# Row statistics of six chunks taken at once in the routing block of a gated cross-attention kernel

## Chip, cores and metric

The kernel runs on one core of a Trainium2 chip. The metric is the device time of one execution in microseconds, as the median of several runs. Engines are named PE (TensorE), DVE (VectorE), ACT (ScalarE), POOL (GpSimd) and SP (SyncE); PEld is PE's weight load. L859 is line 859 of the kernel before.

## The reference, cut to what matters

Four residual blocks work on x of 4 x 1024 rows of 256 columns: cross-attention to a context of 64 rows, a mixture of experts, self-attention with the context as prefix, and a quantised projection. The change touches the second block:

```python
x = x + tanh(g_ffn[0]) * moe(layernorm(x))

def layernorm(x, eps=1e-5):
    return (x - mean(x)) / sqrt(var(x) + eps)

def moe(xt):                                  # 4096 rows of 256
    scores = sigmoid(xt @ gate_w.T)           # 16 experts
    _, idx = top_k(scores + gate_b, 4)
    w = take_along_axis(scores, idx)
    w = 2.5 * w / sum(w)
    y = sum over the 4 chosen experts e of w_e * (silu(xt @ w1_e.T) * (xt @ w3_e.T)) @ w2_e.T
    return y + (silu(xt @ w1_s.T) * (xt @ w3_s.T)) @ w2_s.T      # one shared expert
```

## The kernel before

x stays in SBUF (`x_sb`) for the whole kernel. The rows are worked on in 8 chunks of 512 (`CHUNKS = 8`), each of 4 tiles of 128 rows (`TC = 4`). The mixture block has two stages. The routing stage goes through the chunks 0 to 7: it normalises the rows, computes the gate, chooses 4 experts for each row, works out the row's place in each expert's region of a DRAM buffer (`expert_rows`), sends the row there four times, and runs the shared expert. The group stage then reads the sent rows back in 58 groups of 384 rows with transposing DMAs (L828), multiplies them with the group's expert, and stores the results.

Each engine has its own program, written out by hand in order; semaphores tie them together.

DVE, in the routing stage: `statistics(0)`, `normalised(0)`, `statistics(1)`, `normalised(1)`, and then for each chunk c the body `choose(c)`, `statistics(c+2)`, `hidden(c)`, `slots(c)`, `hidden_low(c)`, `normalised(c+2)`, `add_shared(c)`. `statistics` takes four bn_stats (L926), four bn_aggr (L930) and an addition of eps (L933), which counts up `s_var`. `normalised` waits for `s_rstd` (the inverse root, from POOL), scales four tiles (L940), waits for ACT's half-precision copy of them (L870), and subtracts it (L945). `choose` (L950 to L983) picks the experts. `hidden` (L989) multiplies the shared expert's halves. `slots` (L999 to L1009) waits for the ranks from PE, and its last instruction, L1009, counts up `s_slot`, for which POOL waits. `hidden_low` is L994, and `add_shared` (L1014) waits for the shared expert's result from PE.

POOL, for each chunk: waits for `s_slot`, then issues 16 indirect DMAs (L859, "sends"), each of 128 rows of 1 KB. After the first 8 of them it computes the inverse roots of the chunk after next by a power operation on 128 x 4 values (`rstd_of(c+2)`, L842). In chunk 6, which has no such chunk left, it runs instead a power operation whose result nobody reads (L855) and waits for its end (`s_break`); chunk 7 has neither.

```python
for j in range(TC):
    if j == TC // 2 and c + 2 < CHUNKS:
        rstd_of(c + 2)
    elif j == TC // 2 and c + 1 < CHUNKS:
        nc.gpsimd.tensor_tensor(pause4[:], half[:], half[:], ALU.pow).then_inc(s_break, 1)
        pool.wait_ge(s_break, 1)
```

ACT, for each chunk: the SiLU of the shared expert (L886), a half-precision copy of its product (L888), two copies of the next chunk's transposed rows from PSUM (L877) and their gate's tanh (L879), and the half-precision copy of the rows of chunk c+2 (L870). From chunk 4 on that last copy first waits until the sends of the chunk four before have landed, since four row buffers are in use.

PE, for each chunk: the shared expert's gate and up products (L1146), the ranks (L1168 to L1176), transposes (L1121) and gate products (L1133) of the next chunk, and the shared expert's down products (L1156).

After the last `slots`, DVE computes `tables()`: first the end of each expert's rows, then the group tables. When the first is there, SP and ACT each issue 8 plain DMAs of 384 KB that fill the space behind the rows of each expert with zeros (`fill_tail`, L805). SP then waits for the group tables, for the landing of all 128 sends and of all 16 fills, and issues the transposing DMAs of the group stage (L828), by which PE begins its groups.

Of the kernel before, what the change touches and what calls it, by code (L numbers as in the profile page):

```python
# [25 lines left out]
ALU = mybir.AluOpType  # L26
AX = mybir.AxisListType
F32, F16, BF16 = mybir.dt.float32, mybir.dt.float16, mybir.dt.bfloat16
# [4 lines left out]
P = 128  # L33
B, L, D = 4, 1024, 256
# [5 lines left out]
TC = CH // P  # L40
# [99 lines left out]
def flamingo(nc, x, ctxT, mask, g_xattn, g_ffn, wqT0, wkT0, wvT0, woT0, gwT, gb, w13T, w2T, w13sT, w2sT,  # L140
# [8 lines left out]
    with ExitStack() as ctx:  # L149
        def sb(name, shape, dt):  # L150
            return ctx.enter_context(nc.sbuf_tensor(name, shape, dt))
# [6 lines left out]
        small = sb("small", [P, 6656], F32)  # L158
        at = {}

        def view(region, name, shape, dt):

            size = 1
            for s in shape[1:]:
                size *= s
            words = size * mybir.dt.size(dt) // 4
            off = at.get(region.name, 0)
            at[region.name] = off + words
            assert off + words <= region.shape[1], (name, off + words)
            v = region[0:shape[0], off:off + words]  # L170
            if dt != F32:
                v = v.bitcast(dt)
            if len(shape) > 2:
                names = "abcd"[:len(shape) - 1]
                v = v.rearrange(f"p ({' '.join(names)}) -> p {' '.join(names)}",
                                **dict(zip(names[1:], shape[2:])))
            return v
# [17 lines left out]
        half = sb("half", [P, TC], F32)  # L195
# [4 lines left out]
        mv = sb("mv", [P, TC, 2], F32)  # L200
        ve = sb("ve", [P, TC], F32)
        rstd = sb("rstd", [P, TC], F32)
        xn = sb("xn", [P, TC, D], F32)

        def tile_of(t):
            return x_sb[:, bass.ds(t, 1), :].rearrange("p a d -> p (a d)")
# [82 lines left out]
        with ExitStack() as sc:  # L289
            def sem(name):  # L290
                return sc.enter_context(nc.semaphore("p_" + name))
# [5 lines left out]
            @block.sync  # L297
            def _(sp):
                for dst, src in ((ctxT_sb, ctxT), (wkT_sb, wkT0), (wvT_sb, wvT0)):
                    sp.dma_start(dst, src.rearrange("(k p) n -> p k n", p=P)).then_inc(s_ctx, 16)  # L300
                sp.dma_start(mrow[0:1, :], mask.rearrange("b s -> (b s)").unsqueeze(0)).then_inc(s_mask, 16)
                for dst, src in ((wqT_sb, wqT0), (woT_sb, woT0), (wf_sb[:], wf)):
                    sp.dma_start(dst, src.rearrange("(k p) n -> p k n", p=P)).then_inc(s_in, 16)
                sp.wait_ge(s_in, 3 * 16)
# [107 lines left out]
        with ExitStack() as sc:  # L412
# [6 lines left out]
            CHUNKS, OF_ACT, OF_DVE = 2 * B, 14, 2  # L419
# [4 lines left out]
            s_var, s_rstd, s_xn = sem("var"), sem("rstd"), sem("xn")  # L424
# [341 lines left out]
        expert_tab = view(small, "expert_tab", [P, GROUPS], I32)  # L766
        start_tab = view(small, "start_tab", [P, GROUPS], I32)
        tail_tab = view(small, "tail_tab", [P, E], I32)
        assert at["small"] <= small_consts, (at["small"], small_consts)

        def halves(t, b):

            return t[:, b, :, 0:D].bitcast(F16).rearrange("p j (s n) -> p j s n", s=2)
# [4 lines left out]
        with ExitStack() as sc:  # L778
# [3 lines left out]
            s_var, s_rstd, s_xn, s_hi, s_lo = sem("var"), sem("rstd"), sem("xn"), sem("rows_high"), sem("rows_low")  # L782
# [7 lines left out]
            s_tail, s_break = sem("tails"), sem("break")  # L790
# [6 lines left out]
            CHUNKS = 2 * B  # L797
# [40 lines left out]
            @block.gpsimd  # L838
            def _(pool):
                def rstd_of(c):  # L840
                    pool.wait_ge(s_var, c + 1)
                    nc.gpsimd.tensor_tensor(rstd[:], ve[:], half[:], ALU.pow).then_inc(s_rstd, 1)  # L842

                rstd_of(0)
                nc.gpsimd.memset(fill[:], 0.0).then_inc(s_const, 1)
                nc.gpsimd.memset(counts[:, 0, :], 0.0).then_inc(s_const, 1)
                rstd_of(1)
                for c in range(CHUNKS):
                    b = c % ROW_BUFS
                    pool.wait_ge(s_slot, c + 1)  # L850
                    for j in range(TC):
                        if j == TC // 2 and c + 2 < CHUNKS:
                            rstd_of(c + 2)
                        elif j == TC // 2 and c + 1 < CHUNKS:
                            nc.gpsimd.tensor_tensor(pause4[:], half[:], half[:], ALU.pow).then_inc(s_break, 1)  # L855
                            pool.wait_ge(s_break, 1)
                        for r in range(TOPK):
                            at_ = j * TOPK + r
                            nc.gpsimd.indirect_dma_start(  # L859
                                out=xs, out_offset=bass.IndirectOffsetOnAxis(ap=sloti[:, b, at_:at_ + 1], axis=0),  # L860
                                in_=rows[:, b, j, :], in_offset=None).then_inc(s_sent[b], 16)
# [51 lines left out]
            def _(dve):  # L913
                norm_order, pick_order = Order(dve, s_norm, 0), Order(dve, s_pick, 0)
# [9 lines left out]
                def statistics(c):  # L924
                    for j in range(TC):
                        ins = nc.vector.bn_stats(stats[:, j, :], tile_of(c * TC + j))  # L926
                    norm_order.mark(ins)
                    norm_order.wait()
                    for j in range(TC):
                        ins = nc.vector.bn_aggr(mv[:, j, :], stats[:, j, :])  # L930
                    norm_order.mark(ins)
                    norm_order.wait()
                    nc.vector.tensor_scalar(ve[:], mv[:, :, 1], 1e-5, None, ALU.add).then_inc(s_var, 1)  # L933

                def normalised(c):
                    dve.wait_ge(s_rstd, c + 1)
                    if c:
                        dve.wait_ge(s_lo, c)
                    for j in range(TC):
                        ins = nc.vector.tensor_scalar(xn[:, j, :], tile_of(c * TC + j), mv[:, j, 0:1], rstd[:, j:j + 1],  # L940
                                                      ALU.subtract, ALU.mult)
                    ins.then_inc(s_xn, 1)
                    dve.wait_ge(s_hi, c + 1)
                    h2 = halves(rows, c % ROW_BUFS)
                    nc.vector.tensor_tensor(h2[:, :, 1, :], xn[:], h2[:, :, 0, :], ALU.subtract).then_inc(s_lo, 1)  # L945
# [41 lines left out]
                def hidden(c):  # L987
                    dve.wait_ge(s_silu, c + 1)
                    nc.vector.scalar_tensor_tensor(out=h_buf[:], in0=ps[:, 5, :], scalar=1.0 / WS, in1=s_buf[:],  # L989
                                                   op0=ALU.mult, op1=ALU.mult).then_inc(s_h, 1)  # L990

                def hidden_low(c):
                    dve.wait_ge(s_hh, c + 1)
                    nc.vector.tensor_tensor(hl[:], h_buf[:], hh[:], ALU.subtract).then_inc(s_hl, 1)  # L994
# [16 lines left out]
                def add_shared(c):  # L1011
                    dve.wait_ge(s_y, c + 1)
                    xt = x_sb[:, c * TC:(c + 1) * TC, :].rearrange("p t d -> p (t d)")
                    nc.vector.scalar_tensor_tensor(out=xt, in0=ps[:, 6:8, :].rearrange("p a n -> p (a n)"), scalar=tgs[:, 0:1],  # L1014
                                                   in1=xt, op0=ALU.mult, op1=ALU.add).then_inc(s_added, 1)
# [47 lines left out]
                EARLY = 4  # L1063
                for c in range(CHUNKS):
                    choose(c)
                    if c + 2 < CHUNKS:
                        statistics(c + 2)
                    hidden(c)
                    slots(c)
                    hidden_low(c)  # L1070
                    if c + 2 < CHUNKS:
                        normalised(c + 2)
                    if c + 1 == CHUNKS:
                        pick_order.wait()
                        tables()
                        for early in range(EARLY):
                            homes(early)
                    add_shared(c)
# [207 lines left out]
        with ExitStack() as sc:  # L1286
            def sem(name):
# [5 lines left out]
            order = [(c, n, "act" if n[0] == "v" else "dve") for c in range(2 * B) for n in  # L1293
                     [f"x{k}{c % 2}" for k in range(KH)] + list(SPLITS[c % 2]) + [f"v{i}" for i in VALUES[c % 2]]]
            turn = {(c, n): i for i, (c, n, _) in enumerate(order)}
            N_ACT, N_SPLIT = len(VT), len(QN + KN)

# [13 lines left out]
            s_var, s_rstd, s_xn = sem("var"), sem("rstd"), sem("xn")  # L1311
# [641 lines left out]
        with ExitStack() as sc:  # L1953
# [7 lines left out]
            CHUNKS = 2 * B  # L1961
# [5 lines left out]
            s_var, s_rstd, s_xn = sem("var"), sem("rstd"), sem("xn")  # L1967
# [245 lines left out]
```

## Time and profile before

| what | time, us |
|---|---|
| median of 3 runs | 1525.58 (1525.09 to 1527.82) |
| span of the profiled execution | 1543.6 |
| routing stage, from the first send to the end of the last one, in the profile | 266.9 to 455.8 |
| from there to the first transposing DMA | 455.8 to 468.9 |
| group stage | 468.9 to 659.8 |

The profiled execution's own time is its span; the profile has no other time for it, and it is 18.0 us longer than the median of the runs. Times of rows are microseconds from the start of that span. "Idle before" is the time an engine stood still before an instruction, with what ended it.

### The profile page before, as it was taken

The numbers are of one execution on the slowest core, as the hardware profiler recorded it, in microseconds if no ns is written. First come the engines' busy times: TensorE is split into PE (matmuls) and PEld (weight loads), VectorE is DVE, ScalarE is ACT, GpSimd is POOL, SyncE is SP. The second block draws the span as 40 slices with busy tenths as digits, with TensorE's granted clock in tenths as the row PEclk, the third lists the DMA queues.
The fourth block names the chain that finished last, engine by engine and source line by source line (L and its number), as shares of the span: only waits on it lengthen the run. The fifth ranks groups of instructions, "written<-read, shape, count | busy, mean of one in ns | idle before, by whom it ended". The sixth has DMA issues, their size and how long they took to land. (4 is left out here: it accounts for less than half of the span.)

```text
span 1543.6 us, 23798 instructions
## 1 busy us (share of the span) xinstructions
PE 1113.8 (72%) x8155; PEld 569.9 (37%) x8155; DVE 1014.9 (66%) x1856; ACT 637.1 (41%) x1280; POOL 486.5 (32%) x539
## 2 busy tenths in 40 slices
PE   3799985342407999805465568999999999998757
PEld 2355553121204666502232323333333333331646
DVE  4899985455453766525556387888888888870665
ACT  0455553111102333201122207777677767775430
POOL 1243341767760000078777061111111111111110
PEclk7999997656657999956767759999999999995988
DMA  6001100222259999943656431111211121100003
GB/s 204 22 21 42 41 1 14 89 85 86 91 200 214 250 258 259 244 122 89 210 182 196 143 101 40 55 38 39 59 54 38 39 59 53 38 2 1 1 0 109
DMA packets 183649, 146.24 MB, mean 95 GB/s; under 512 B 102638, under 2 KB 160494, under 8 KB 183546
## 3 DMA queue, kind: packets, MB, share of 16 engines
q1 hardware_dynamic: 162570, 102.61, 25.3%
q0 software_dynamic: 12288, 33.57, 6.7%
q10 hardware_dynamic: 8688, 8.66, 1.7%
q8 instruction: 68, 1.11, 0.3%
q14 instruction: 35, 0.29, 0.1%
HBM read 53.11 MB, written 68.55 MB: 79 GB/s over the span
## 5 line engine op out<-in xcount | busy, mean ns | idle before, releaser
L1782 DVE TENSOR_REDUCE small<-ps 128x2 f32<-128x960 f32 (+6 forms) x384 | 379.0, 1040 | 56.8 <-PE ps L1837 56.5
L1761 ACT ACTIVATE region<-ps 128x512 f32<-128x512 f32 (+5 forms) x768 | 343.1, 532 | 110.0 <-PE ps L1851 108.6
L1732 POOL TENSOR_SCALAR_AFFINE_SELECT region<-region 128x512 f32<-128x512 f32 (+2 forms) x160 | 87.7, 548 | 427.4 <-ACT region L1761 427.4
L1851 PE MATMUL ps<-region 50*128 50x512 f16 (+5 forms) x896 | 198.6, 332 | 26.7 <-ACT region L1761 23.7
L1927 PE MATMUL ps<-region 128*32 128x512 f32 (+5 forms) x1792 | 192.9, 504 | 2.0 <-POOL region L1732 1.5
L1200 PE MATMUL ps<-region 128*128 128x384 f16 x696 | 125.2, 331 | 38.8 <-DMA region<-expert_rows 38.0
L859 POOL DMA_INDIRECT expert_rows<-region,small x128 | 130.6, 1020 | 65.1 <-issue 36.6
L1837 PE MATMUL ps<-region 48*128 48x480 f16 (+6 forms) x896 | 141.4, 333 | 13.5 <-DVE small L1782 11.3
L1365 POOL DMA_INDIRECT region<-result_rows,home x128 | 133.5, 1043 | 38.0 <-issue 36.8
L1851 PEld LDWEIGHTS ps<-region 50*128 50x128 f16 (+1 forms) x896 | 54.2, 95 | 211.3 <-ACT region L1761 195.6
L1200 PEld LDWEIGHTS ps<-region 128*128 x696 | 67.6, 99 | 83.5 <-issue 45.5
L474 POOL TENSOR_TENSOR region<-region,small 128x1024 f32<-128x1024 f32 x32 | 61.0, 1917 | 118.4 <-DVE small L585 118.4
L1523 PE MATMUL ps<-region 128*128 128x512 f16 (+1 forms) x240 | 62.7, 435 | 42.0 <-DVE region L1462 32.8
L1436 DVE SCALAR_TENSOR_TENSOR x_sb<-region,weights,x_sb 128x256 f32<-128x256 f32 x128 | 52.1, 477 | 52.4 <-DMA region<-result_rows,home 52.4
L1082 DVE SCALAR_TENSOR_TENSOR region<-ps,region 128x384 f32<-128x384 f32 x58 | 32.3, 558 | 74.4 <-ACT region L902 74.3
L1832 PE MATMUL ps<-small 64*128 64x128 bf16 (+1 forms) x768 | 68.8, 245 | 17.0 <-POOL small L1713 11.9
L902 ACT ACTIVATE region<-ps 128x384 f32<-128x384 f32 x58 | 28.5, 491 | 122.2 <-PE ps L1200 122.2
L1213 PE MATMUL ps<-region 128*128 x522 | 67.4, 275 | 2.5 <-DVE region L1094 2.5
L1837 PEld LDWEIGHTS ps<-region 48*128 48x128 f16 x896 | 49.1, 97 | 51.3 <-DVE small L1782 47.2
L653 PE MATMUL ps<-region,small 128*128 128x512 f32 x128 | 65.4, 592 | 0.0
L1353 POOL MEMSET small<- 128x1 f32 x1 | 0.1, 101 | 204.0 <-POOLq L778 204.0
L1094 DVE COPY region<-ps 128x768 f32<-128x768 f32 x58 | 55.0, 947 | 3.4 <-PE ps L1213 3.4
(237 smaller groups left out, 1693.3 us busy)
## 6 DMA issues: line engine op xcount, KB each, us to landing
result_rows<-region SPq DMA_DIRECT2D x58, 384.0 KB, 4.1
region<-v_parts SPq DMA_DIRECT2D x16, 576.0 KB, 4.1
v_parts<-region SPq DMA_DIRECT2D x14, 576.0 KB
region<-k_parts SPq DMA_DIRECT2D x96, 68.0 KB, 2.2
region<-q_parts SPq DMA_DIRECT2D x96, 64.0 KB, 2.1
k_parts<-region SPq DMA_DIRECT2D x16, 272.0 KB
x_sb<-in_x ACTq DMA_DIRECT2D x8, 512.0 KB, 9.1
region<-in_w13T SPq DMA_DIRECT2D x16, 256.0 KB, 3.0
```

Of the source, the lines that this page charges most:

```text
L653: ins = nc.tensor.matmul(o, qT[:, m, j * P:(j + 1) * P], kbd[:, m, bass.ds(b, 1), :].rearrange("p a n -> p (a n)"), start=False, stop=True)
L859: nc.gpsimd.indirect_dma_start(out=xs, out_offset=bass.IndirectOffsetOnAxis(ap=sloti[:, b, at_:at_ + 1], axis=0), in_=rows[:, b, j, :], in ...
L1200: ins = nc.tensor.matmul(ps[:, 2 * (g % DEEP) + half_, 0:GROUP], w, xgT[:, g % G_BUFS, part, kh, :], start=n == 0, stop=n == 5)
L1213: ins = nc.tensor.matmul(ps[:, 6 + j // 2, (j % 2) * D:(j % 2 + 1) * D], (hgh, hgl)[part][:, g % DEEP, j * P:(j + 1) * P], flat((w2h, w2l) ...
L1365: nc.gpsimd.indirect_dma_start(out=yg[c % 2][:, j, r, :], out_offset=None, in_=ys, in_offset=bass.IndirectOffsetOnAxis(ap=home[:, c, at_:a ...
L1732: nc.gpsimd.affine_select(out=t, in_=t, compare_op=ALU.is_ge, fill=0.0, base=r0, pattern=[[0, G], [1, w]], channel_multiplier=-1).then_inc ...
L1761: nc.scalar.activation(dst, src, ACT.Exp, scale=SCALE).then_inc(s_exp, 1)
L1782: nc.vector.tensor_reduce(nmp[:, qt, :, p0:p0 + np_, place], s_pair(n + first)[:, :, 0:np_ * nk] .rearrange("p e (h k) -> p e h k", h=np_) ...
L1832: nc.tensor.matmul(o, mask_id[rows[half], part, :], mask_dg[rows[half], part, 0:np_, :], start=part == 0, stop=False, skip_group_check=True)
L1837: ins = nc.tensor.matmul(banks[half][:, p * nk:(p + 1) * nk], q_of(r, v)[:, p0 + p, qt * P:(qt + 1) * P], k_of(r, v)[:, p0 + p, k0:k0 + nk ...
L1851: ins = nc.tensor.matmul(o, k_of(rr, tbuf)[:, pair, kt * P:kt * P + rows], q_of(rr, tbuf)[:, pair, q0:q0 + nq], start=True, stop=True)
L1927: ins = nc.tensor.matmul(ps[32 * h:32 * h + 32, O_BANK, q0 - hf * CH:q0 - hf * CH + nq], vg[0:rows, buf, (kt * G + h) * 32:(kt * G + h + 1 ...
```

## The change

The row statistics of the chunks 2 to 7 are no longer taken chunk by chunk, two chunks ahead. DVE takes them all at once, 24 tiles, after `hidden_low(0)`, and POOL computes all their inverse roots in one power operation on 128 x 24 values in the middle of the sends of chunk 0. In the chunks 1 to 5, where the power operation of the chunk after next stood among the sends, there is now the same pause as in chunk 6. `normalised` reads the means and inverse roots of the chunks 2 to 7 from the new tables.

```diff
+        REST = 2 * B - 2
+        stats_rest = view(small, "stats_rest", [P, REST * TC, 6], F32)
+        mv_rest = view(small, "mv_rest", [P, REST * TC, 2], F32)
+        ve_rest = view(small, "ve_rest", [P, REST * TC], F32)
+        rstd_rest = view(small, "rstd_rest", [P, REST * TC], F32)
...
                     for j in range(TC):
-                        if j == TC // 2 and c + 2 < CHUNKS:
-                            rstd_of(c + 2)
+                        if j == TC // 2 and c == 0:
+                            pool.wait_ge(s_var, 3)
+                            nc.gpsimd.tensor_tensor(rstd_rest[:], ve_rest[:], half[:, 0:1].to_broadcast([P, REST * TC]),
+                                                    ALU.pow).then_inc(s_rstd, 1)
                         elif j == TC // 2 and c + 1 < CHUNKS:
                             nc.gpsimd.tensor_tensor(pause4[:], half[:], half[:], ALU.pow).then_inc(s_break, 1)
-                            pool.wait_ge(s_break, 1)
+                            pool.wait_ge(s_break, c)
...
+                def statistics_rest():
+                    for t in range(REST * TC):
+                        ins = nc.vector.bn_stats(stats_rest[:, t, :], tile_of(2 * TC + t))
+                    norm_order.mark(ins)
+                    norm_order.wait()
+                    for t in range(REST * TC):
+                        ins = nc.vector.bn_aggr(mv_rest[:, t, :], stats_rest[:, t, :])
+                    norm_order.mark(ins)
+                    norm_order.wait()
+                    nc.vector.tensor_scalar(ve_rest[:], mv_rest[:, :, 1], 1e-5, None, ALU.add).then_inc(s_var, 1)
+
                 def normalised(c):
-                    dve.wait_ge(s_rstd, c + 1)
+                    dve.wait_ge(s_rstd, min(c, 2) + 1)
                     if c:
                         dve.wait_ge(s_lo, c)
                     for j in range(TC):
-                        ins = nc.vector.tensor_scalar(xn[:, j, :], tile_of(c * TC + j), mv[:, j, 0:1], rstd[:, j:j + 1],
+                        if c < 2:
+                            mean, scale = mv[:, j, 0:1], rstd[:, j:j + 1]
+                        else:
+                            t = (c - 2) * TC + j
+                            mean, scale = mv_rest[:, t, 0:1], rstd_rest[:, t:t + 1]
+                        ins = nc.vector.tensor_scalar(xn[:, j, :], tile_of(c * TC + j), mean, scale,
                                                       ALU.subtract, ALU.mult)
...
                     choose(c)
-                    if c + 2 < CHUNKS:
-                        statistics(c + 2)
                     hidden(c)
                     slots(c)
                     hidden_low(c)
+                    if c == 0:
+                        statistics_rest()
                     if c + 2 < CHUNKS:
                         normalised(c + 2)
```

## Rows read from the trace of the kernel before

**Rows 1.** Busy time by stretch: us, each engine's busy time (instructions), clock, DMA share, GB/s

```profile
266.90:455.80 188.90, 62.48 (x480) 38.86 (x480) 90.62 (x327) 27.73 (x40) 137.89 (x135) 0.64 0.29 103
...
468.90:659.80 190.90, 176.34 (x1218) 118.86 (x1218) 115.22 (x190) 58.80 (x116) 0.02 (x1) 0.96 1.06 240
```

**Rows 2.** POOL's groups of instructions: busy us, mean ns of one, idle before and what ended it

```profile
L859 POOL DMA_INDIRECT expert_rows<-region,small x128 | 130.6, 1020 | 65.1 <-issue 36.6 <-DVE small L1009 28.2 <-POOL small L855 0.3
...
L474 POOL TENSOR_TENSOR region<-region,small 128x1024 f32<-128x1024 f32 x32 | 61.0, 1917 | 118.4 <-DVE small L585 118.4
...
L842 POOL TENSOR_TENSOR rstd<-ve,half 128x4 f32<-128x4 f32 x8 | 8.3, 1035 | 21.4 <-DVE ve L933 21.3
...
L855 POOL TENSOR_TENSOR small<-half 128x4 f32<-128x4 f32 x1 | 1.0, 1041 | 0.0
```

**Rows 3.** Timeline of chunk 0: start, us, engine, line, operation, idle before in brackets

```profile
262.63 1.40 DVE L926 BATCH_NORM_STATS2 stats<-x_sb 128x6 f32<-128x256 f32 x4
264.06 0.38 DVE L930 BATCH_NORM_AGGREGATE mv<-stats 128x2 f32<-128x6 f32 x4
...
264.56 0.68 DVE L989 SCALAR_TENSOR_TENSOR region<-ps,region 128x512 f32<-128x512 f32 x1
...
266.48 0.68 DVE L994 TENSOR_TENSOR region<-region 128x512 f16<-128x512 f32 x1
266.89 1.45 POOL L859 DMA_INDIRECT expert_rows<-region,small  x1 [14.27 <-DVE small L1009]
...
277.24 1.05 POOL L842 TENSOR_TENSOR rstd<-ve,half 128x4 f32<-128x4 f32 x1
278.33 1.60 DVE L940 TENSOR_SCALAR xn<-x_sb,mv,rstd 128x256 f32<-128x256 f32 x4 [11.17 <-POOL rstd L842]
```

**Rows 4.** Timeline from the middle of chunk 4 to chunk 5

```profile
376.23 1.04 POOL L842 TENSOR_TENSOR rstd<-ve,half 128x4 f32<-128x4 f32 x1
377.31 1.42 DVE L940 TENSOR_SCALAR xn<-x_sb,mv,rstd 128x256 f32<-128x256 f32 x4 [10.82 <-POOL rstd L842]
...
379.91 1.23 DVE L945 TENSOR_TENSOR region<-xn,region 128x1024 f16<-128x1024 f32 x1 [1.18 <-ACT region L870]
380.21 1.76 POOL L859 DMA_INDIRECT expert_rows<-region,small  x1 [0.31 <-issue]
...
390.90 1.15 POOL L859 DMA_INDIRECT expert_rows<-region,small  x1 [2.57 <-DVE small L1009]
```

**Rows 5.** Timeline: first sends of chunks 1, 6 and 7, and the last send

```profile
292.12 1.15 POOL L859 DMA_INDIRECT expert_rows<-region,small  x1 [3.72 <-DVE small L1009]
...
413.68 1.15 POOL L859 DMA_INDIRECT expert_rows<-region,small  x1 [0.64 <-issue]
...
435.33 0.96 POOL L859 DMA_INDIRECT expert_rows<-region,small  x1 [0.30 <-issue]
...
454.84 0.96 POOL L859 DMA_INDIRECT expert_rows<-region,small  x1 [0.30 <-issue]
```

**Rows 6.** Timeline of PE and DVE from chunk 6 to chunk 7

```profile
416.40 2.72 PE L1156 MATMUL ps<-region 128*128 128x256 f16 x12
...
424.72 1.28 DVE L1014 SCALAR_TENSOR_TENSOR x_sb<-ps,tgs,x_sb 128x1024 f32<-128x1024 f32 x1 [10.72 <-remote]
...
433.29 0.22 DVE L999 TENSOR_TENSOR small<-ps,small 128x64 f32<-128x64 f32 x1 [2.21 <-remote]
...
434.55 0.17 DVE L1009 CAST small<-small 128x16 int32<-128x16 f32 x1
```

**Rows 7.** Timeline of SP's DMA issues between the stages

```profile
438.90 26.76 SPq L805 DMA_DIRECT2D expert_rows<-region  x8
468.91 16.12 SPq L828 DMA_TRANSPOSE region<-expert_rows  x7
```

**Rows 8.** Timeline of the next block: eighth indirect DMA, and its reader on DVE

```profile
672.77 0.95 POOL L1365 DMA_INDIRECT region<-result_rows,home  x1 [0.30 <-issue]
...
675.51 3.26 DVE L1436 SCALAR_TENSOR_TENSOR x_sb<-region,weights,x_sb 128x256 f32<-128x256 f32 x8 [5.76 <-DMA region<-result_rows,home]
```

## The prediction

> **What bounds the kernel now.** I first read the table of busy time by stretch. In the routing stage POOL is the busiest engine (137.9 of 188.9 us, DVE 90.6), and it still stands idle for over a quarter of the time; in the group stage PE is busy 176.3 of 190.9 us, so that stage has a bound of its own and should only begin earlier or later as a whole [rows 1]. Then the groups of POOL: the 128 sends take 130.6 us, and of their 65.1 us of idle time 36.6 are the gap of 0.30 us that the engine leaves after each send anyway. What is left are 28.2 us in which POOL waits for DVE's last slot instruction, L1009 [rows 2]. 14.3 of these lie before the first send and are the stage's start; 3.7 lie before chunk 1, and the other 10.2 before the chunks 2 to 5, 2.57 each; before chunk 6 it is 0.64, which the view books as gap [rows 3 to 5].
>
> The timeline says why DVE is late. In the middle of a chunk POOL computes the inverse roots, behind eight sends in its own order; DVE has stood still for 10.8 us when they come. Then `normalised`, `add_shared`, the next `choose`, `statistics` and `slots` follow, and the next chunk's first send comes at 390.90, 13.6 us after DVE went on at 377.31 [rows 4]. POOL's remaining eight sends last some 11 us of that. POOL waits for DVE, which waited for POOL: a loop through both, 24.3 us a chunk from chunk 1 to chunk 6 ((413.68 - 292.12) / 5) [rows 5].
>
> The end of the stage is a second matter. The last send ends at 455.80 [rows 5], yet the group stage's first transposing DMA is issued at 468.91; SP is still issuing the fills until 465.66 [rows 7]. They begin only after the last L1009, at 434.72 [rows 6]: from there to 468.91 are 34.2 us. So slots and fills set the group stage's start now, and the sends are 13 us early.
>
> **The change part by part.** *Start of chunk 0.* `statistics(2)` goes from before `hidden(0)`: 264.56 - 262.63 = 1.93 us [rows 3]. ACT's SiLU, for which `hidden(0)` waits, is ready by then but for about 0.1 us, so I count 1.8: the first send at 265.1, the middle of chunk 0 at 275.4 instead of 277.24.
>
> *Statistics of six chunks.* Per tile a bn_stats takes 1.40 / 4 = 0.35 and a bn_aggr 0.38 / 4 = 0.095 us [rows 3]: 24 tiles make 8.4 + 2.3, and with the addition some 10.9 us. They begin after `hidden_low(0)`, at 267.16 - 1.8 = 265.4, and end at 276.3. POOL therefore waits 1 us in the middle of chunk 0, with eight sends behind it, and starts the power operation at 276.4. The statistics themselves are hidden behind the first eight sends but for that; without these sends they would cost all 10.9 us.
>
> *The power operation.* 128 x 4 values take 1.04 us; no row has 24 columns. POOL's operation on 128 x 1024 of another kind takes 1.92 us [rows 2], so its columns can be nearly free: the lower bound is 1.04. The upper one is six times as much, 6.2. A power is work per value, unlike a product, but some of the 1.04 must be the instruction's own; I take the middle, 3.6. (GPSIMD Engine Reference of the Trainium skill, section 3.1, gives 2.6 cycles per element for an operation with two inputs: an estimate of 0.04 us for 20 more columns at 1.2 GHz, by which the gain would be 2.5 us more; no run here shows it for a power.) `normalised(2)` then starts at about 280.0 instead of 278.33, 1.7 late. `statistics(3)` no longer stands before the slots of chunk 1, 1.93 early. Chunk 1 begins on POOL at 291.9 instead of 292.12. POOL itself would be ready for it at 290.1 (280.0 and the 10.1 us from the power's end to chunk 1, less its wait of 3.7).
>
> *Chunks 1 to 6.* DVE no longer waits for POOL in the middle, so the loop is cut. Six power operations of 1.04 leave POOL's order and six pauses of 1.04 stand there (one of them already did), so POOL's busy time stays [rows 2]. The pause's extra wait is about 0.1 us each. Chunk 6 shows a chunk with a pause and without idle time: 435.33 - 413.68 = 21.65 us [rows 5]. The chunks 1 to 5, their waits taken out but for the gap, took (121.56 - 10.2 - 0.64 + 5 x 0.30) / 5 = 22.4; the surplus is a send of 1.76 us that lies beside DVE's L945, where the others take 0.96 [rows 4, 5]. I take 22.0: six chunks make 132.0, chunk 7 begins at 423.9 instead of 435.33, and its sends end 20.5 us later, at 444.4. The bounds are 442.3 and 446.8 for the chunks alone, and 2.6 us on each side for the power operation.
>
> On that surplus a rule of the Trainium skill can be weighed: "SBUF — State Buffer", section "Who interferes with whom", says that a DVE instruction with two inputs in SBUF contends with a POOL instruction that reads SBUF. The long send beside L945 agrees with it, but many other sends lie beside DVE's work and show 0.96. By the rule each chunk would take 22.4, since no idle time is left into which L945 could fall: the sends would end at 446.8.
>
> *The fills.* How early are the slots of chunk 7? Without waits for POOL DVE's loop is 13.6 - 1.9 + 0.7 (`hidden_low`), 12.4 us [rows 3, 4]. But chunk 6 shows another figure. There `normalised` is gone already, and still the slots of chunk 7 come 21.3 us after those of chunk 6 (413.4 to 434.72). PE's down products end at 419.12, and DVE, waiting for nothing else, goes on with L1014 at 424.72; L999 starts at 433.29, 2.2 us of idle time before it with no releaser at hand [rows 6]. Signals from PE are late there, for a reason that the trace doesn't name, and chunk 6 is the one chunk like those to come. So the last slots come between 291.6 + 6 x 12.4 = 366 (the four row buffers hold them back somewhat) and 291.6 + 6 x 21.3 = 419.4. With 34.2 us after them the fills allow the group stage at 453.6 at the latest. The sends allow it at 446.9: the end of an indirect DMA to its reader is 1.8 us (673.72 to 675.51) [rows 8], and I add 0.7 for SP. A loop under 20.0 us lets the sends decide.
>
> *The sum.* The group stage begins between 446.9 and 453.6; I take the middle, 450.2, which is 18.7 us earlier than 468.91. What follows waits for nothing but the groups. 1543.6 - 18.7 = 1524.9 in the profiled execution; the runs are 1.2% shorter, so 1525.6 - 18.5 = **1507 us**. With the cheap power operation, chunks of 21.65 and the sends deciding, the gain is 26.7 us (1499); with the dear one and the fills at 21.3 us a chunk 12.7 us (1513).
>
> **The rivals.** *Most of it is not seen.* If the late signals take more than in chunk 6, DVE's loop becomes the stage's bound: at 24 us a chunk the last slots come at 435.6 and the group stage where it is now, 1525. In favour: the new chunks have `normalised`'s 2.6 us and `add_shared` too, with more signals between engines. Against: chunk 6 waits 10.7 us for PE's down products [rows 6], and `normalised` would fit into that wait. A loop of 22.5 would give 8 us, 1517.
>
> *Slower: the pause itself delays the signals.* The late signals stand in the one chunk that has the pause, and the change puts it into all. If the pause is the cause, POOL's idle time doesn't cure it, and the loop is that of chunk 6 with `normalised`'s own time on top, 21.3 + 4.3 (L940 at 377.31 to about 381.6, where L1014 follows) = 25.6 us: the last slots at 291.6 + 153.6 = 445.2, 10.5 us later than now, 1536. It decides from 23.9 us on. Against: the signals are late in chunk 6 before the pause has run, already at 416 to 419, and a wait that POOL's order makes on itself touches no other engine by its words.
>
> *The change opens nothing.* Were the sends not ahead of the fills, only the idle time of POOL would count, and a dear power operation would eat some of it: without any gain at the fills the sum is 455.8 - 444.4 = 11.4 us, 1514. That holds if in the runs without a profiler PE's signals are not late, so that the fills are not 13 us behind there. The 18 us between span and runs speak for something of the kind.
>
> **How the numbers follow.** The likeliest case, POOL's idle time gone and the fills at most as late as in chunk 6, has 0.62: 1499 to 1513 around 1507. Only POOL's own 11 us: 0.16, around 1514. DVE's loop at 22.5 to 24: 0.12, 1517 to 1525. The pause: 0.06, 1536. The rest, 0.04, is divided. The range 1499 to 1517 takes in the first two and part of the third, and leaves 2 in 10. Within 0.2% (3 us, about what a measurement of this kernel can tell from no change: its runs lie 2.7 us apart) falls part of the third case, 0.07; slower 0.08; faster 0.85.
>
> **What would show each step.** One power operation of 128 x 24 near 276, between 1.04 and 6.2 us, with about 1 us of idle time before it. Idle time before the first sends of the chunks 2 to 7 at the gap of 0.30, the last send ending near 444. DVE's L940 of the chunks 3 to 7 no longer released by POOL. The fills begun before 420 and over before the last send lands, SP's first L828 near 450. The prediction is wrong if POOL still waits for L1009 in the later chunks, if the waits marked as late in chunk 6 stand in every chunk and DVE's loop passes 22 us, or if the group stage, started earlier, is longer than its 190.9 us.

## The result, and the profile after

| kernel | median of runs, us | ratio to before [95%] | span of its profile |
|---|---|---|---|
| before, in the same comparison | 1525.58 (1525.09 to 1530.77, 5 runs) | | 1543.6 [rows 1] |
| after | 1514.22 (1508.31 to 1515.86, 5 runs) | 0.9928 [0.9901, 0.9955] | 1513.8 |

The change saves 11.4 us in the runs: faster, since the ratio's interval lies below 1, and inside the range, but 7 us short of the forecast of 1507. The two profiled executions are 29.8 us apart, which the runs don't repeat, so what follows asks first which part of that belongs to the change.

Busy time by stretch, kernel after, columns as in [rows 1]: the routing stage from the first send to the end of the last one, and the group stage.

```profile
266.00:445.90 179.90, 57.47 (x480) 35.55 (x480) 95.06 (x338) 27.62 (x40) 140.85 (x135) 0.63 0.36 128
448.10:636.80 188.70, 174.42 (x1218) 118.29 (x1218) 115.22 (x190) 58.79 (x116) 0.00 (x1) 0.97 1.07 243
```

The routing stage is 9 us shorter, with POOL's busy time up by 3 us; the group stage hardly changed (190.9 us in [rows 1]). POOL's group of sends, and the timeline of POOL, both of the kernel after (L866 is the send, L859 the power operation, L862 the pause, L1032 the last slot instruction):

```profile
L866 POOL DMA_INDIRECT expert_rows<-region,small x128 | 130.4, 1019 | 51.4 <-issue 36.4 <-DVE small L1032 13.2 <-POOL small L862 1.7
```

```profile
266.00 1.45 POOL L866 DMA_INDIRECT expert_rows<-region,small  x1 [12.55 <-DVE small L1032]
...
276.37 4.19 POOL L859 TENSOR_TENSOR small<-small,half 128x24 f32<-128x24 f32 x1
...
292.20 1.15 POOL L866 DMA_INDIRECT expert_rows<-region,small  x1 [0.65 <-DVE small L1032]
...
302.33 1.04 POOL L862 TENSOR_TENSOR small<-half 128x4 f32<-128x4 f32 x1
303.66 1.04 POOL L866 DMA_INDIRECT expert_rows<-region,small  x1 [0.29 <-POOL small L862]
...
307.53 1.91 POOL L866 DMA_INDIRECT expert_rows<-region,small  x1 [0.30 <-issue]
...
425.94 0.96 POOL L866 DMA_INDIRECT expert_rows<-region,small  x1 [0.30 <-issue]
...
444.93 0.96 POOL L866 DMA_INDIRECT expert_rows<-region,small  x1 [0.30 <-issue]
```

The wait for DVE's slots, 28.2 us in [rows 2], is 13.2, of which 12.55 lie before the first send and 0.65 before chunk 1. No later chunk waits for DVE. Single sends of up to 2 us are still there, as in [rows 4].

The timeline of DVE after, and two lines of the waits from 240 to 480 us (engine, what it waited for, us, times, longest):

```profile
266.19 7.93 DVE L944 BATCH_NORM_STATS2 small<-x_sb 128x6 f32<-128x256 f32 x24
274.15 1.69 DVE L948 BATCH_NORM_AGGREGATE small<-small 128x2 f32<-128x6 f32 x24
275.88 0.40 DVE L951 TENSOR_SCALAR small<-small 128x24 f32<-128x24 f32 x1
280.59 1.42 DVE L963 TENSOR_SCALAR xn<-x_sb,small 128x256 f32<-128x256 f32 x4 [4.31 <-POOL small L859]
...
307.38 1.22 DVE L968 TENSOR_TENSOR region<-xn,region 128x1024 f16<-128x1024 f32 x1 [1.33 <-ACT region L877]
...
382.80 0.25 DVE L1032 CAST small<-small 128x16 int32<-128x16 f32 x1
```

```profile
DVE xn L963 <- POOL small L859: 4.3, 1, 4.3
...
ACT region L877 <- DMA expert_rows<-region,small: 17.3, 2, 10.2
```

Behind the first send DVE waits for POOL's roots once, and then runs ahead: its last slots are ready at 382.80, 43 us before chunk 7's first send, though the four row buffers hold it back (the second line of the waits: ACT waits until earlier sends have landed, and DVE waits for ACT's copy). SP's DMA issues after, the fills and the first transposing DMAs, and the first instruction that waits for the end of the group stage:

```profile
384.69 12.30 SPq L810 DMA_DIRECT2D expert_rows<-region  x8
448.15 14.85 SPq L833 DMA_TRANSPOSE region<-expert_rows  x7
```

```profile
636.80 0.10 POOL L1376 MEMSET small<- 128x1 f32 x1 [190.91 <-POOLq L783]
```

The transposing DMAs begin 2.26 us after the last send's end (448.15 - 445.89); in the profile of before it was 13.1 us [rows 5, 7].

### The profile page after: what moved, and what is told of

Read it like the earlier page. It is cut to its first block and busy times, and to the rows that moved or that the text cites. A ratio compares the mean times of both kernels' runs of the same rounds, so it can differ in the third digit from the quotient of the medians.

```text
span 1513.8 us, 23781 instructions
## 1 busy us (share of the span) xinstructions
PE 1106.2 (73%) x8143; PEld 567.0 (37%) x8155; DVE 1013.5 (67%) x1851; ACT 637.0 (42%) x1280; POOL 485.9 (32%) x539
## 3 DMA queue, kind: packets, MB, share of 16 engines
q8 instruction: 68, 1.11, 0.3%
## 5 line engine op out<-in xcount | busy, mean ns | idle before, releaser
L866 POOL DMA_INDIRECT expert_rows<-region,small x128 | 130.4, 1019 | 51.4 <-issue 36.4
L1388 POOL DMA_INDIRECT region<-result_rows,home x128 | 130.4, 1019 | 38.0 <-issue 36.3
L1376 POOL MEMSET small<- 128x1 f32 x1 | 0.1, 99 | 190.9 <-POOLq L783 190.9
L1950 PEld LDWEIGHTS ps<-region 128*32 128x32 f32 (+1 forms) x1792 | 36.0, 109 | 55.4 <-issue 31.3
```

Of the source, the lines that this page charges most:

```text
L866: nc.gpsimd.indirect_dma_start(out=xs, out_offset=bass.IndirectOffsetOnAxis(ap=sloti[:, b, at_:at_ + 1], axis=0), in_=rows[:, b, j, :], in ...
L1388: nc.gpsimd.indirect_dma_start(out=yg[c % 2][:, j, r, :], out_offset=None, in_=ys, in_offset=bass.IndirectOffsetOnAxis(ap=home[:, c, at_:a ...
L1950: ins = nc.tensor.matmul(ps[32 * h:32 * h + 32, O_BANK, q0 - hf * CH:q0 - hf * CH + nq], vg[0:rows, buf, (kt * G + h) * 32:(kt * G + h + 1 ...
```

## The experiments

The theory (A): in an ordinary execution the sends set the start of the group stage in both kernels. The late signals from PE (the waits of [rows 6] that are marked `remote`, which means that no instruction which could release them ended near their end) and the long fills [rows 7] belonged to the one profiled execution of before, and the change is worth what POOL no longer waits. The rival: the slots and fills are late in every execution of before, as in its profile, and the larger gain at the stage is given back later. The kernels ran on two chips, each with runs of before beside them, to which the ratios refer: after again, power by chunk, power of 4 columns and no pause beside a median of 1523.26, the four others beside 1524.65 (the row of after is that of the result). "Stage" is the time from the first send to the end of the last one, in the profile of each.

| kernel | median, us (range, runs) | ratio to before [95%] | stage, us | first transposing DMA |
|---|---|---|---|---|
| before, second profile | 1529.02 (1) | | 188.7 | 458.44 |
| after | 1514.22 (1508.31 to 1515.86, 5) | 0.9928 [0.9901, 0.9955] | 179.9 | 448.15 |
| after, again | 1514.36 (1504.37 to 1519.26, 7) | 0.9934 [0.991, 0.9959] | 179.2 | 446.04 |
| late fills | 1519.25 (1507.09 to 1526.2, 12) | 0.9963 [0.9937, 0.999] | 179.9 | 452.06 |
| power by chunk | 1510.6 (1503.11 to 1518.35, 6) | 0.9918 [0.989, 0.9946] | 179.0 | 446.11 |
| power first | 1511.25 (1505.37 to 1514.01, 6) | 0.9911 [0.9882, 0.994] | 175.1 | 443.42 |
| power of 4 columns | 1509.07 (1508.0 to 1509.62, 5) | 0.9904 [0.989, 0.9918] | 175.8 | 442.94 |
| no pause | 1506.69 (1506.15 to 1507.25, 4) | 0.9888 [0.9871, 0.9905] | 173.8 | 441.59 |
| no pause at all | 1506.94 (1499.78 to 1507.99, 6) | 0.9883 [0.9857, 0.9909] | 173.1 | 438.81 |

Runs of one kernel lie up to 19 us apart, so differences of a few us are read from the stage, not from medians. The first send stands at 263.4 to 267.5 us in these profiles. 1.7 us of that are the change's (POOL waits 12.55 us before it instead of 14.27), and the length of the stage leaves them out.

**Both kernels once more.** No edit: the kernel after,

> The changed kernel once more, with a second profile. If the 11.4 us that the runs gained are POOL's idle time alone (theory A), its time is again about 1514 us and its own profile has no late signals from PE: the group stage's first transposing DMA follows the last send's end by about 2.3 us. If the profile of before showed what its runs do, and the gain at the fills was lost again later (theory B), the group stage or the block behind it is longer here than the 188.7 us and 220.6 us of the first profile by some 7 us in the runs.

and the kernel before.

> The kernel before, profiled a second time. Theory A (the late signals and the 34.2 us from the last slots to the first transposing DMA belong to the one profiled execution): a span near 1522 us, L1009 of chunk 7 near 426, the first transposing DMA at 459 to 462 and so 13 to 16 us later than in the changed kernel, not 20.8. Theory B (every execution has them): 468.9 again, span 1543.

Timelines of the second profile of before: POOL, DVE, and SP's issues.

```profile
413.96 1.15 POOL L859 DMA_INDIRECT expert_rows<-region,small  x1 [0.66 <-DVE small L1009]
...
436.06 1.15 POOL L859 DMA_INDIRECT expert_rows<-region,small  x1 [0.30 <-issue]
...
455.22 0.96 POOL L859 DMA_INDIRECT expert_rows<-region,small  x1 [0.30 <-issue]
```

```profile
418.32 1.28 DVE L1014 SCALAR_TENSOR_TENSOR x_sb<-ps,tgs,x_sb 128x1024 f32<-128x1024 f32 x1 [4.04 <-PE ps L1156]
...
425.90 0.17 DVE L1009 CAST small<-small 128x16 int32<-128x16 f32 x1
```

```profile
427.84 12.41 SPq L805 DMA_DIRECT2D expert_rows<-region  x8
458.44 15.04 SPq L828 DMA_TRANSPOSE region<-expert_rows  x7
```

POOL's stage is that of the first profile (188.7 against 188.9 us; its waits before the chunks 2 to 5 are 2.6 again), but what lies behind differs: L1014 follows PE in chunk 6 without the late signal, the last slots are there at 425.90 instead of 434.55 [rows 6], SP issues the fills in 12.41 instead of 26.76 us [rows 7], and the transposing DMAs begin 2.26 us after the last send. So the sends set the start in this execution, whose span (1527.1 us) is near the runs of before. From 458.44 to 448.15 or 446.04 are 10.3 to 12.4 us, less than the 13 to 16 expected, and about the gain of the runs (11.4 and 8.9). Theory A holds and nothing is given back later: the group stage takes 188.9 us in this profile and 188.7 after, and what follows it 879.8 and 877.0.

**Late fills.** How far are the fills from being on the path? In the kernel after they are held back until the sends of chunk 6 have landed, which is when before has them.

```diff
                 sp.wait_ge(s_tabs, 1)
+                sp.wait_ge(s_sent[2], 2 * TC * TOPK * 16)
                 for e in range(0, E, 2):
...
                 act.wait_ge(s_tabs, 1)
+                act.wait_ge(s_sent[2], 2 * TC * TOPK * 16)
                 for e in range(1, E, 2):
```

> The changed kernel with its fills held back until the sends of chunk 6 have landed, which is about where they lie in the kernel before. Theory A (fills behind the slots of chunk 7 set the group stage's start, and the change took them off the path by letting DVE run ahead): fills from about 425, the first transposing DMA at 425 + 31 = 456 to 459 instead of 446 to 448, so 9 to 12 us slower than the changed kernel, 1524. Rival (the fills are hidden by the sends even there): 1514.

SP's issues with late fills, and POOL's last send:

```profile
427.38 12.44 SPq L810 DMA_DIRECT2D expert_rows<-region  x8
452.06 15.75 SPq L834 DMA_TRANSPOSE region<-expert_rows  x7
```

```profile
443.94 0.96 POOL L867 DMA_INDIRECT expert_rows<-region,small  x1 [0.30 <-issue]
```

Now the fills decide: the first transposing DMA comes 24.7 us after their first issue, 7.2 after the last send's end. They cost 4 to 6 us at the group stage's start, and some 5 in the medians; the expectation was too high, since it reckoned with slower fills. Without late signals before had its fills at 427.84. With the same 24.7 us they would allow the transposing DMAs at about 452.5 (an estimate), 6 us ahead of 458.44. A gain of more than 6 us thus needs earlier fills, and the change brings them, since DVE runs ahead.

**Power by chunk.** Statistics at once, but each chunk's power operation stays in the middle of the sends two chunks before: only `statistics` has left the loop.

```diff
-                        if j == TC // 2 and c == 0:
+                        if j == TC // 2 and c + 2 < CHUNKS:
                             pool.wait_ge(s_var, 3)
-                            nc.gpsimd.tensor_tensor(rstd_rest[:], ve_rest[:], half[:, 0:1].to_broadcast([P, REST * TC]),
-                                                    ALU.pow).then_inc(s_rstd, 1)
+                            nc.gpsimd.tensor_tensor(rstd_rest[:, c * TC:(c + 1) * TC], ve_rest[:, c * TC:(c + 1) * TC],
+                                                    half[:], ALU.pow).then_inc(s_rstd, 1)
...
-                    dve.wait_ge(s_rstd, min(c, 2) + 1)
+                    dve.wait_ge(s_rstd, c + 1)
```

> One part of the change alone: the statistics are taken at once after the slots of chunk 0, but POOL computes the inverse roots chunk by chunk as before, 4 columns in the middle of each chunk, so the loop through POOL and DVE is closed again, only shorter by the 1.93 us of the statistics. Theory A1 (what the loop was too long by is nearly the statistics): POOL waits about 0.65 us before the chunks 2 to 6 instead of 2.57, loses 0.35 x 5 and saves 3.15 of the power operation and 0.1 x 5 of pauses: about 1512 us. Rival A2 (cutting the loop is what counts): POOL waits some 2.5 us before each chunk again, 1522 us.

POOL's timeline of it, the first sends of the chunks 1 and 2:

```profile
287.93 1.15 POOL L866 DMA_INDIRECT expert_rows<-region,small  x1 [0.65 <-DVE small L1032]
...
310.63 1.15 POOL L866 DMA_INDIRECT expert_rows<-region,small  x1 [0.66 <-DVE small L1032]
```

The loop is still closed, and POOL waits 0.66 us a chunk where it waited 2.57 [rows 4]: 1.91 less, the 1.9 us that `statistics` took of it. The stage is as long as after's. Taking the statistics out gives the whole gain; the single power operation cuts the loop for good, and pays for that with its 4.19 us and the pauses.

**Power first.** The other way to cut the loop, in the kernel before: POOL computes the roots of chunk c+2 ahead of its wait for the slots of chunk c. Statistics stay where they were; the pause stays in chunk 6.

```diff
+                    if c + 2 < CHUNKS:
+                        rstd_of(c + 2)
                     pool.wait_ge(s_slot, c + 1)
                     for j in range(TC):
-                        if j == TC // 2 and c + 2 < CHUNKS:
-                            rstd_of(c + 2)
-                        elif j == TC // 2 and c + 1 < CHUNKS:
+                        if j == TC // 2 and c == CHUNKS - 2:
```

> The kernel before with one line moved: POOL computes the inverse roots of chunk c+2 before the sends of chunk c instead of after eight of them; statistics as before, pause in chunk 6 as before. Theory A (POOL's place in the loop is what makes DVE late): DVE gets them 10 us earlier, POOL waits for L1009 no more, sends end near 441, some 3 us earlier than in the changed kernel, since no power of 24 columns stands there: 1511 us. Rival (the statistics must leave the loop): POOL waits 2 us a chunk again and the time is 1520 or more.

POOL's timeline of it, from the last send of chunk 0 to chunk 1:

```profile
286.94 0.96 POOL L859 DMA_INDIRECT expert_rows<-region,small  x1 [0.30 <-issue]
287.91 1.06 POOL L842 TENSOR_TENSOR rstd<-ve,half 128x4 f32<-128x4 f32 x1
289.16 1.04 POOL L859 DMA_INDIRECT expert_rows<-region,small  x1 [0.18 <-issue]
```

No wait over 0.30 us is left between chunks, the stage is 4 to 5 us shorter than after's, and the runs gain 13.4 us on before where after's gain 11.4 and 8.9; the medians' intervals overlap. Neither the gathered statistics nor the operation on 24 columns is needed for the gain: it is enough that POOL's roots don't stand behind eight sends. Power by chunk is the other way: there they still do, and it is enough that the statistics are out of the loop.

**Power of 4 columns.** The price of the wide operation. This kernel leaves out the inverse roots of five chunks, so it computes something else and only its times are of use.

```diff
+                nc.gpsimd.memset(rstd_rest[:], 1.0)
...
-                            nc.gpsimd.tensor_tensor(rstd_rest[:], ve_rest[:], half[:, 0:1].to_broadcast([P, REST * TC]),
-                                                    ALU.pow).then_inc(s_rstd, 1)
+                            nc.gpsimd.tensor_tensor(rstd_rest[:, 0:TC], ve_rest[:, 0:TC], half[:], ALU.pow).then_inc(s_rstd, 1)
```

> The changed kernel with the power operation on 4 columns instead of 24; the inverse roots of the chunks 3 to 7 are left out and stand at 1.0. It prices the power operation: 4.19 us in the first profile, 1.04 here. Theory A: POOL and DVE both wait for it, so all 3.15 us are on the path: chunk 1 begins 3 us earlier, 1511 us. Rival (it is hidden behind something): 1514.

```profile
275.19 1.04 POOL L860 TENSOR_TENSOR small<-small,half 128x4 f32<-128x4 f32 x1
```

That is POOL's timeline: 1.04 against 4.19 us, 0.16 us for each further column. The stage is 3.3 to 4.1 us shorter, about the 3.15 by which the operation is, so all of it lies on the path.

**No pause**, in the chunks 1 to 5 (chunk 6 keeps its own), and **no pause at all**:

```diff
-                        elif j == TC // 2 and c + 1 < CHUNKS:
+                        elif j == TC // 2 and c == CHUNKS - 2:
                             nc.gpsimd.tensor_tensor(pause4[:], half[:], half[:], ALU.pow).then_inc(s_break, 1)
-                            pool.wait_ge(s_break, c)
+                            pool.wait_ge(s_break, 1)
```

```diff
-                        elif j == TC // 2 and c + 1 < CHUNKS:
-                            nc.gpsimd.tensor_tensor(pause4[:], half[:], half[:], ALU.pow).then_inc(s_break, 1)
-                            pool.wait_ge(s_break, c)
```

> The changed kernel without the pauses of the chunks 1 to 5; the one of chunk 6 stays. Theory A (the stage ends with POOL's last send): each pause costs 1.04 us, 0.29 us of waiting for its end, so 5 x 1.33 = 6.6 us less, sends ending 6.6 us earlier, 1507.6 us. Rival 1 (fills or slots set the group stage's start): no change, 1514. Rival 2 (the pause is needed to let signals or descriptors through): sends longer than 0.96 us or waits for PE of several us, and 1514 or more.

> The changed kernel without any pause. Theory A (the stage ends with POOL's last send): 1.33 us less than without the pauses of the chunks 1 to 5 alone, 1505.4 us, sends ending 8.0 us earlier than in the changed kernel. Rival (112 sends in a row hold up signals or descriptors): sends longer than 0.96 us in the later chunks, 1507 or more.

The last send and the first transposing DMAs without any pause, in the timelines of POOL and SP:

```profile
435.59 0.96 POOL L863 DMA_INDIRECT expert_rows<-region,small  x1 [0.30 <-issue]
```

```profile
438.81 13.24 SPq L833 DMA_TRANSPOSE region<-expert_rows  x6
```

Five pauses, each 1.33 us with its wait, should give 6.6; the stage is 5.4 to 6.1 us shorter and the median 7.7 below after's on the same chip. The sixth adds 0.6 at the stage and nothing that the runs tell. No send of the chunks 6 and 7 is longer for it (0.97 us at most), so nothing points to the rival. These are the fastest kernels of the study, at 1506.7 and 1506.9. No signal is late in either profile, so the pause's absence does not bring that on, nor does its presence.

## Why the prediction was right, and where its size was off

**POOL's idle time: right.** The loop through POOL and DVE was there, and the change cuts it. The working foresaw the end of the last send at 444.4; it came at 445.89 and 443.77 in two profiles. Step by step: the statistics took 10.1 us (10.9 foreseen) and cost POOL next to no wait; the power operation took 4.19 (3.6); chunk 1 began at 292.20 (291.9); six chunks took 22.29 us each, (425.94 - 292.20) / 6 (22.0).

DVE's loop took 12.2 to 12.5 us (12.4) until the row buffers held it back. The cheap bound for the power operation, 20 more columns for next to nothing, did not hold.

**The long send** makes most of the difference between 22.0 and 22.29. In the kernel after, five of the six half-precision differences (L968) that follow the first send lie beside a send of 1.70 to 2.00 us instead of 0.96, as at 307.38 beside 307.53 above; chunk 6, which has no long send, took 21.35. The rule of the Trainium skill in "SBUF — State Buffer", section "Who interferes with whom", that a DVE instruction with two inputs in SBUF contends with a POOL instruction that reads SBUF, agrees with these five, and the 22.4 a chunk that the working took from it was nearer than my 22.0. It is not the whole story: L988, with two inputs of 128 x 256, lies beside seven sends of 0.96 to 0.97 us.

**The fills, mis-sized: this is the step that made 1507 out of 1514.** The reading "from there to 468.91 are 34.2 us. So slots and fills set the group stage's start now, and the sends are 13 us early" was true of one execution alone. There the slots came 8.7 us later (434.55 against 425.90), and from the first fill on SP to the first transposing DMA passed 30.0 us (438.90 to 468.91) where late fills shows 24.7. In the other profile of before the sends set the start, at 458.44, and the gain there is 10.3 to 12.4 us, not 18.7. Of the likeliest case's 18.7 us the 10.5 between 468.91 and 458.44 never belonged to the change. On the other side the sends' mark of 446.9 came out (448.15 and 446.04), and not the middle of 450.2, which gives 3.3 us back: 18.7 - 10.5 + 3.3 = 11.5, and the runs gained 11.4. That the fills would come earlier was right (they were begun at 384.69, foreseen before 420), but its weight was not: in the ordinary execution of before they would be done 6 us before the sends, not 13 after them. One figure beside it is off as a sum: the loop under which the sends decide is (446.9 - 34.2 - 291.6) / 6 = 20.2 us, not 20.0.

**The third rival is what happened**: "The change opens nothing" at the fills, POOL's own 11.4 us, 1514. The condition that it named was no late signals in runs without a profiler; the second profile of before has none either, so the profiler alone does not bring them. I had its cue (the profile 18.0 us longer than the runs) and gave it 0.16. **Most of it is not seen** fell: DVE's last slots come at 382.80. **The pause delays signals** fell: with six pauses no wait of the profile after is marked as late.

What stays open is why that execution was late. L1014 started 5.6 us after PE's last product ended in the trace [rows 6], in the second profile 0.04 us after it (418.28 to 418.32). The ends of products are modelled, so PE itself may have been late and not its signal. And it was not PE alone: between the fills (L805) single register operations of SP took up to 1.11 us and of ACT up to 0.70, in the second profile at most 0.05. That trace also holds fewer records of semaphores counting up, 13,804 against 16,900. Waits marked `remote` stand in none of the nine other profiles, with pauses or without, with dense sends or with idle time between them. No run brought them back, so their cause was not tested.

## What to carry to other kernels

When two engines wait for each other once a chunk, look for the small operation that one issues behind a long row of its own work: moving it ahead, or its inputs out of the loop, gives back the wait on both sides, and filling its old place with a pause takes part of it away again. Before a forecast rests on one profiled execution that is over 1% longer than the runs, read a second profile, or do the sum also without the waits that name no releaser: the stage that they delay may not be the bound in the runs. A step that comes second to the one removed has a slack of its own, and only an experiment that holds it back tells how much.

## What the runs showed of the hardware

A power operation on POOL grows with its columns, 1.04 us at 128 x 4 and 4.19 at 128 x 24, though a 128 x 1024 operation of another kind takes 1.92 [rows 2]. Waits marked `remote` stood in one profile of ten: five of DVE and ACT in the routing stage, 1.0 to 10.7 us long, and 13 of ACT in the block behind the group stage, 30.5 us together. That execution was 16.5 us longer than the other of the same kernel (1543.6 against 1527.1): 10.5 at the group stage's start, 2.0 in that stage (190.9 against 188.9) and 4.0 behind it (883.8 against 879.8).
